# A fused gated long convolution and ternary feed-forward kernel: joined last projection step, swapped projection order, deferred gate store, halved last chunk

**Trace summary.** How to read it: one execution, slowest core, us unless ns; L and a number is a source line. 1 busy time by engine, 2 the same in 40 slices (tenths; PEclk the granted TensorE clock), 3 DMA queues, 4 the chain that set the end, 5 groups by cost and what they waited for, 6 DMA issues and landing times.

```text
span 845.3 us, 24948 instructions
## 1 busy us (share of the span) xinstructions
PE 814.5 (96%) x9280; PEld 684.4 (81%) x9281; DVE 604.0 (71%) x992; ACT 542.2 (64%) x861; POOL 195.5 (23%) x235
## 2 busy tenths in 40 slices
PE   7899999999999979999999999999999999999997
PEld 3588888888888757788888888888888888888997
DVE  7989899999899754556565656556646656667997
ACT  6989899989989854455555555544444444444773
POOL 4944565565565000000100011000000000100000
PEclk9999999999999989999999999999999999999999
DMA  8863423422421558688868788678888877951896
GB/s 227 236 235 123 177 101 109 188 100 103 182 113 74 168 189 188 145 176 164 196 154 185 156 183 200 143 160 190 192 143 182 185 178 131 220 109 43 223 320 232
DMA packets 90541, 141.99 MB, mean 168 GB/s; under 512 B 12845, under 2 KB 70590, under 8 KB 89470
## 3 DMA queue, kind: packets, MB, share of 16 engines
q1 hardware_dynamic: 72846, 101.80, 50.3%
q0 software_dynamic: 7728, 28.05, 10.4%
q10 hardware_dynamic: 9920, 11.54, 4.1%
HBM read 97.39 MB, written 43.97 MB: 167 GB/s over the span
## 4 chain that ended last, share of the span: by engine, by line
PE 53%; DVE 5%; issue 4%; DVEq 0%
PE pp L1451 15%; PE py L1470 14%; PE pf L1420 12%; PE pf L1426 3%; PE py L1438 2%; PE py L1510 2%; DVE pp L1200 2%; DVE GC L1210 1%; DVE xb L1210 1%; PE pp L467 1%; PE pp L469 1%; PE pp L468 1%; PE pf L467 1%; PE pf L468 1%; PE pf L469 1%
## 5 line engine op out<-in xcount | busy, mean ns | idle before, releaser
L1344 ACT ACTIVATE r_hi<-r 128x512 fp32r<-128x512 f32 x128 | 80.8, 632 | 126.3 <-DVE r L1215 126.3
L1339 ACT ACTIVATE r<-pf,fscale 128x512 f32<-128x512 f32 x128 | 88.0, 688 | 103.1 <-PE pf L1426 102.1
L1470 PEld LDWEIGHTS py<-vwin,lead 64*64 64x64 f32 x5120 | 133.6, 133 | 24.6 <-issue 24.6
L1470 PE MATMUL py<-vwin,lead 64*64 64x128 f32 (+4 forms) x5120 | 147.8, 266 | 1.1 <-issue 1.1
L1420 PE MATMUL pf<-tokens,split_a 128*128 (+1 forms) x512 | 139.5, 394 | 0.7 <-issue 0.7
L1451 PE MATMUL pp<-wproj,r_hi 128*128 128x256 f32 x512 | 134.7, 296 | 4.9 <-DVE GC L1210 1.8
L1220 DVE TENSOR_TENSOR r_lo<-r,r_hi 128x512 fp32r<-128x512 f32 x128 | 88.1, 689 | 67.2 <-ACT r_hi L1344 67.1
L1451 PE MATMUL pp<-wproj,r_lo 128*128 128x256 f32 x512 | 126.9, 281 | 1.1 <-issue 1.1
L1451 PEld LDWEIGHTS pp<-wproj,r_hi 128*128 128x128 f32 x512 | 96.2, 188 | 21.9 <-issue 8.7
L508 POOL TENSOR_SCALAR lead<-lead,norms 128x256 f32<-128x256 f32 x64 | 110.2, 1732 | 3.9 <-POOL norms L502 3.4
L705 DVE SCALAR_TENSOR_TENSOR xc<-ctrls,taps,xc 128x512 f32<-128x512 f32 x128 | 96.5, 792 | 17.9 <-ACT xc L806 17.0
(11 more groups left out here) (212 smaller groups left out, 1622.6 us busy)
## 6 DMA issues: line engine op xcount, KB each, us to landing
lead<-filters SPq DMA_DIRECT2D x128, 320.0 KB, 6.2
xnT_hbm<-split_b SPq DMA_DIRECT2D x30, 512.0 KB, 3.8
tokens<-xnT_hbm POOLq DMA_DIRECT2D x30, 512.0 KB, 4.7
lead<-in_attn_x SPq DMA_DIRECT2D x16, 512.0 KB, 3.9
gc_hbm<-xc SPq DMA_DIRECT2D x16, 512.0 KB, 2.6
GC<-gc_hbm SPq DMA_DIRECT2D x32, 256.0 KB, 6.2
out<-GC ACTq DMA_DIRECT2D x15, 512.0 KB, 7.4
GC<-in_attn_x POOLq DMA_DIRECT2D x9, 512.0 KB, 7.6
```

The source lines that it names most:

```text
L1339: act.activation(r[j][:, :], pf[:, j, :], ACT.Relu, scale=fscale[:, m:m + 1]).then_inc(relu_done, 1)
L1344: act.activation(r_hi[j][:, :], r[j][:, :], ACT.Copy).then_inc(r_hi_done, 1)
L1470: last = pe.matmul(py[g % 2][q * BW:(q + 1) * BW, side, l, :, A:NB], tile[rows, q * PAIR + l, j * BW:(j + 1) * BW], vwin[g % 2][rows, q, l ...
```

**Timings so far.**

| what | value |
|---|---|
| median of 3 runs | 844.11 us (843.82 to 844.96) |
| the profiled execution, its own time | 846.87 us |
| its span | 845.3 us |
| PE busy | 814.5 us (96%) |
| DVE, ACT busy | 604.0 us (71%), 542.2 us (64%) |
| PEclk in 40 slices | 9 in all slices but slice 15 (295.9 to 317.0 us), which has 8 |
| `L1451` PE `pp<-wproj,r_hi` | 134.7 us busy, 4.9 us idle before, of that 1.8 us released by DVE `GC` L1210 |
| `L806` ACT `xc<-ctrls,taps` | 49.9 us busy, 2.1 us idle before, of that 2.0 us released by a DMA `gc_hbm<-xc` |

**Task.**

```python
def gated_control(u, kw, kb, gw, gb):           # kernel of 3 taps, per channel
    xc = depthwise_conv(u, kw) + kb
    return xc * sigmoid(xc @ gw + gb)

xn = layernorm(x)
proj = xn @ in_proj_w + in_proj_b               # 768 columns: v, ctrl 0, ctrl 1
v = proj[..., :256]
for i in range(2):
    v = fft_conv(v, filter_i)                   # a causal convolution over 2048 tokens
    v = v * gated_control(proj[..., (i + 1) * 256:(i + 2) * 256], ...)
attn = v @ out_proj_w + out_proj_b
h = bitlinear(xn, w_fc) + gate * (xn @ v.T @ fast_b.T @ u.T)     # 1024 hidden
ffn = bitlinear(relu(h) ** 2, w_proj)           # ternary weights times a scale
out = x + attn + ffn
```

**Modification.** It does five things.

- In the last step (s0 = NCH) the second gates use the other control buffer, `ctrl[0]`, in place of `xc`, and ScalarE runs that step by a function of its own: four first taps, four high halves, four sigmoids, the transposed gates. TensorE runs each set of gates by high halves first, as each comes, and then by low halves; its filler matmuls ahead of them are 5 and not 7.
- The last store of the second gates is issued by the mixing block's SyncE at its start. GpSimd's load of `srow` and ScalarE's loop wait for it there.
- In a group, `fc(2g)` comes before the first down projection and not behind it.
- The last chunk of the end is gated, and split into high and low, in two halves of 256 tokens; its output projection starts with the first half.
- Its sum and its store are made in three pieces (2, 1 and 1 tiles of 128 tokens) and not in two halves.

```diff
@@ -602,9 +602,15 @@
 
             return row.rearrange("p (b j) -> p b j", j=BW)
 
-        def mixed(c):
-
-            return xc_blocks[:, :, c, :] if c < KT else blocks(xc[:, c, :])
+        def second_gates(s0):
+
+            return ctrl[NCH % 2][:, KT:2 * KT, 0:CH] if s0 == NCH else xc[:, KT:2 * KT, :]
+
+        tail.append(second_gates(NCH))
+
+        def mixed(c, s0):
+
+            return xc_blocks[:, :, c, :] if c < KT else blocks(second_gates(s0)[:, c - KT, :])
 
         def tapped(buffer, c, k):
 
...
@@ -644,9 +650,9 @@
                     load_ahead[1](sp)
                     sp.wait_ge(gate_mm, 4 * NCH + KT)
                     load_ahead[2](sp)
-                if back:
+                if back and front:
                     wait_alone(sp, gc_done, 4 * s + 4, sp_passed)
-                    sp.dma_start(gc2_hbm[bass.ds(s - 1, 1)].rearrange("c p k t -> (c p) k t"), xc[:, KT:2 * KT, :]).then_inc(gc2_saved, 16)
+                    sp.dma_start(gc2_hbm[bass.ds(s - 1, 1)].rearrange("c p k t -> (c p) k t"), second_gates(s0)).then_inc(gc2_saved, 16)
                 if s0 < 0:
                     store_weights(sp)
 
...
@@ -831,6 +837,27 @@
                         act.wait_ge(stored, 16 * STORES)
                     to_V(lambda out, rows: act.activation(out, rows, ACT.Copy), act, s, s0, parity)
 
+                def transposed_gates():
+                    pk = (s0 - 1) % 4
+                    act.activation(GC1[:, :, bass.ds(batch(act, s - 1, s0 - 1), 1), TB * pk:TB * pk + TB].rearrange("p c n a -> p c (n a)"),
+                                   pn[:, :, :].rearrange("p i c -> p c i"), ACT.Copy).then_inc(gc1_stored, 1)
+
+                def last_gates():
+                    act.wait_ge(xc_ready, 4 * s)
+                    act.wait_ge(gcT_mm, s)
+                    for c in range(4):
+                        first_tap(c)
+                    act.wait_ge(gate_mm, 4 * s)
+                    for c in range(4):
+                        high(c)
+                    for c in range(4):
+                        sigmoid(c)
+                    act.wait_ge(gcT_mm, s + 1)
+                    transposed_gates()
+
+                if s0 == NCH:
+                    last_gates()
+                    return
                 if back:
                     act.wait_ge(gcT_mm, s)
                 first_tap(0)
...
@@ -929,28 +954,44 @@
                     pe.wait_ge(xc_split, 4 * s - 4 + KT * o + KT)
                     for co in range(KT):
                         c = KT * o + co
-                        if front:
-                            pe.wait_ge(ctrl_copied, 4 * s + c + 1)
-                        else:
-                            pe.wait_ge(gc_done, 4 * s - 4 + c + 1)
+                        pe.wait_ge(ctrl_copied, 4 * s + c + 1)
                         for k in range(KT):
                             ws = slice(co * P, (co + 1) * P)
                             last = split_mm(pe, pc[:, c, :], (Wgate[0][:, KT * o + k, ws], Wgate[1][:, KT * o + k, ws]),
                                             (xcs[o][0][:, k, :], xcs[o][1][:, k, :]), k == 0, k == KT - 1)
                         last.then_inc(gate_mm, 1)
+                def last_gates(o):
+                    def passes(co, k, w, x, start=False, stop=False):
+                        c, ws = KT * o + co, slice(co * P, (co + 1) * P)
+                        return pe.matmul(pc[:, c, :], Wgate[w][:, KT * o + k, ws], xcs[o][x][:, k, :], start=start, stop=stop)
+
+                    for k in range(KT):
+                        pe.wait_ge(xc_hi_done, 4 * s - 4 + KT * o + k + 1)
+                        for co in range(KT):
+                            if k == 0:
+                                pe.wait_ge(gc_done, 4 * s - 4 + KT * o + co + 1)
+                            passes(co, k, 0, 0, start=k == 0)
+                            passes(co, k, 1, 0)
+                    for k in range(KT):
+                        pe.wait_ge(xc_split, 4 * s - 4 + KT * o + k + 1)
+                        for co in range(KT):
+                            last = passes(co, k, 0, 1, stop=k == KT - 1)
+                            if k == KT - 1:
+                                last.then_inc(gate_mm, 1)
+
                 if s0 == NCH:
                     pe.wait_ge(flag_step, 12)
                     tail.append(pe.value_load(flag[0:1, 0:1], min_val=0, max_val=1))
                     pe.wait_ge(xn_split, NCH)
                     pe.wait_ge(gcT_mm, NCH)
-                    for _ in range(7):
+                    for _ in range(5):
                         pe.matmul(pT[:, 0, :], ident[:, :], Wvs[:, 0, :, :].bitcast(F32).rearrange("p k c -> p (k c)"), start=True, stop=True)
                 if back:
-                    gates(0)
+                    (gates if front else last_gates)(0)
                 if ahead and s0:
                     next_transposed()
                 if back:
-                    gates(1)
+                    (gates if front else last_gates)(1)
                     pe.wait_ge(gc_done, 4 * s + KT)
                     if front:
                         pe.wait_ge(v_stored, 2 * s + 2)
...
@@ -1044,6 +1085,12 @@
         Gs = GC1[:, :, :, :].rearrange("p (b c) n a -> p b c (n a)", b=SIDES)
         kept = GC1[:, :, :, :].rearrange("p c n a -> p (c n a)")[:, 0:KEPT * TT * D].rearrange("p (c i d) -> p c i d", i=TT, d=D)
 
+        PIECES = ((0, 2), (2, 3), (3, TT))
+
+        def parts(p):
+
+            return [slice(0, CH)] if p < NCH - 1 else [slice(0, CH // 2), slice(CH // 2, CH)]
+
         def kept_sum(j):
             return kept[:, bass.ds(j, 1), :, :].rearrange("p c i d -> p (c i) d")
 
...
@@ -1061,6 +1108,7 @@
 
         @block.sync
         def _(sp):
+            sp.dma_start(gc2_hbm[NCH - 1], tail[0]).then_inc(gc2_saved, 16)
             sp.sem_inc(group_mm, 2)
             sp.sem_inc(near_mm, 2)
             for i in range(2):
...
@@ -1151,10 +1199,11 @@
                 pool.dma_start(xf_hbm[bass.ds(it, 1)].rearrange("c p i d -> (c p) i d"), xb[:, :, :]).then_inc(xf_saved, 16)
 
             pool.dma_start(bo_row[:, :], bass.AP(out_b.tensor, 0, [[0, P], [1, D]])).then_inc(bo_in, 16)
-            pool.dma_start(srow[:, :], bass.AP(scales.tensor, 0, [[0, P], [1, D]])).then_inc(srow_in, 16)
             pool.wait_ge(first_in, 32)
             pool.wait_ge(y_out, 3)
             load_xn(1, 1)
+            pool.wait_ge(gc2_saved, 16 * NCH + 16)
+            pool.dma_start(srow[:, :], bass.AP(scales.tensor, 0, [[0, P], [1, D]])).then_inc(srow_in, 16)
             load_xb(0, True)
 
             def advance(c, i):
...
@@ -1230,11 +1279,15 @@
             def gated(p):
                 dve.wait_ge(yT_mm, p + 1)
                 dve.wait_ge(gc2_loaded[p % GATES], (p // GATES + 1) * (16 * KT))
-                dve.tensor_tensor(blocks(yg[p % 2]), pT[p % 2].rearrange("p t k j -> p k t j"), blocks(gc2[p % GATES]), ALU.mult).then_inc(yg_ready, 1)
+                for part in parts(p):
+                    ts = slice(part.start // BW, part.stop // BW)
+                    dve.tensor_tensor(blocks(yg[p % 2])[:, :, ts, :], pT[p % 2].rearrange("p t k j -> p k t j")[:, :, ts, :],
+                                      blocks(gc2[p % GATES])[:, :, ts, :], ALU.mult).then_inc(yg_ready, 1)
 
             def yg_low(p):
-                dve.wait_ge(yg_hi_done, p + 1)
-                dve.tensor_tensor(ygs[p % 2][1], yg[p % 2], ygs[p % 2][0].bitcast(F32), ALU.subtract).then_inc(yg_split, 1)
+                for n, part in enumerate(parts(p)):
+                    dve.wait_ge(yg_hi_done, p + n + 1)
+                    dve.tensor_tensor(ygs[p % 2][1][:, :, part], yg[p % 2][:, :, part], ygs[p % 2][0][:, :, part].bitcast(F32), ALU.subtract).then_inc(yg_split, 1)
 
             def summed(p):
                 buf = sums[p % KEPT]
...
@@ -1298,10 +1351,10 @@
                 summed(p - 2)
                 yg_low(p)
             summed(NCH - 2)
-            for h in range(2):
-                part = slice(h * TT // 2, (h + 1) * TT // 2)
+            for h, piece in enumerate(PIECES):
+                part = slice(*piece)
                 buf = sums[(NCH - 1) % KEPT][:, part, :]
-                dve.wait_ge(out_mm, NCH + 2 + h)
+                dve.wait_ge(out_mm, NCH + 2 + min(h, 1))
                 dve.wait_ge(sum_loaded[NCH - 1 - KEPT], 16 * KT)
                 dve.tensor_tensor(buf, po[(NCH - 1) % 2][:, part, :], buf, ALU.add).then_inc(out_ready, 1)
 
...
@@ -1360,15 +1413,17 @@
 
             window(0, 0, 0, 0)
             rank_high(0)
+            act.wait_ge(gc2_saved, 16 * NCH + 16)
             for order in range(ORDERS):
                 with act.Fori(0, ITERS - 1) as m:
                     body(order, m, m + ITERS * order, False)
                 body(order, ITERS - 1, ITERS * order + ITERS - 1, True)
 
             def high(c, i):
-                act.wait_ge(yg_ready, c + 3)
                 act.wait_ge(out_mm, c + 1)
```

(37 more changed lines are left out.)

**Outcome.** New time over old: 0.9963, so close to no change.

| what | before | after |
|---|---|---|
| median, measured together | 845.15 us (843.71 to 847.9, 11 runs) | 841.42 us (840.4 to 844.72, 11 runs) |
| ratio | | 0.9963, 95% interval 0.9946 to 0.998 |
| the profiled execution | 846.87 us, span 845.3 | 842.48 us, span 840.8 |

The change made the kernel 3.7 us faster by the medians (the interval allows 1.7 to 4.6), 4.5 us by the two spans. 9.7 us were forecast, and the time lies outside the range of 831.5 to 839 us. The forecast started from 844.1 us, the median of three runs; measured together with the changed kernel the one before took 845.15, so 1.0 us of the distance between 834.4 and 841.42 lies in the starting point.

What follows compares the result with a forecast made beforehand. TensorE was taken to set the time for most of the kernel (814.5 us busy of 845.3), with short waits in three places. 844.1 - 4.5 (projection step) - 4.5 (group order) - 0.7 (end) = 834.4 us, range 831.5 to 839.

Steps and rivals of the forecast that it cites:

- The projection step: Last projection step: taps 2 and 3, written to another buffer, follow taps 0 and 1; mixing's first matmul some 4.5 us earlier.
- The order of the groups: Mixing, each iteration's second group: up projection first covers the wait for VectorE's add, about 0.34 us; 4.5 us counted in all.
- another wait: Mixing iterations: some other wait may take part of the new order's 5 us, so 4.5 us was counted.
- The store moves to the next block's start, where its users come later: Last store of the second gates, issued at the mixing block's start; its users come later, and no cost was counted.
- The end: Last chunk: splitting gives TensorE perhaps 0.4 us, the shorter last addition and its smaller store 0.3 us; 0.7 us together.
- The clock: Granted clock's fall in slice 15: shorter idles may avoid it (about 1.5 us more), or it falls later (as much less).

**Why the forecast had the direction and missed the size.**

The forecast was a sum of three savings, 4.5 us in the last projection step, 4.5 in the order of the groups and 0.7 at the end: 834.4 us. The change made the kernel 3.7 us faster (841.42 us against 845.15, ratio 0.9963, interval 0.9946 to 0.998).

**Main cause of the outcome.** The two larger savings exist, but the order is worth only half of what was forecast, and the kernel's end, which was to win 0.7 us, lost 1.8 in the traces. The last projection step takes 5.2 us less, from its first filler matmul to the mixing's first matmul 14.76 us instead of 19.95; and with the up projection ahead of the down projection an iteration of the mixing takes 28.65 us instead of 28.80. With the old order put back alone the kernel took 844.21 us and an iteration 28.80: the order is worth 2.1 us by the iterations, 2.8 by the medians. In the two traces 7.7 us are won, 5.2 in the projection step and 2.5 in iterations 2 to 15. Against them stand 1.8 us that the end lost behind the last addition, 0.5 us of the first mixing iteration (30.0 to 31.4 us in the five traces with the deferred store beside the load, 30.9 before), and 0.9 us by which the stages ahead happened to be later in the trace after; 4.5 us are left. With the old order back, what is left of the change is worth 1.0 us by the medians (844.21 against 845.21, ratio 0.9989, interval 0.9975 to 1.0003), though the mixing starts 4.4 us earlier in its trace and that span is 2.6 us shorter: 0.85 of that is lost at the end, 1.0 in the ninth iteration and 0.3 in the first, the latter two with a spread between runs of the same size or more. The losses were read from the traces; no run took the end's away, so its share of the medians is not shown. One more microsecond of the miss lies in the starting point: the forecast subtracted from 844.1 us, and beside the changed kernel the one before took 845.15.

**The projection step: right.** Taps 2 and 3 were to be written to another buffer, so that they need not wait for the store of the previous gates, with the mixing some 4.5 us earlier. They start at 296.06 us instead of 300.26, and the mixing at 308.61 instead of 312.94: 4.33 us. The forecast took it for granted that this reaches the end.

**The order of the groups, "the loss is about 0.34 us", 4.5 us counted in 15 iterations: the first step that failed.** VectorE's add had to empty the bank before the down projection could begin, and the up projection was to cover this. The wait was there and was removed (3.4 us in all in the trace before, none after), but each iteration gained 0.14 us and not 0.34. To begin with, the wait cost 0.31 us: the group with it took 6.93 us and the one ahead of it 6.62. The group with the wait got 0.19 us shorter, 6.74 instead of 6.93, where one without any wait takes 6.64. The next limit stands 0.1 us behind: the same add delays VectorE's square and low halves of the group's second tile, done at 466.70 us, and the second down projection starts at 466.76. With VectorE's scaling left out (one run) this group takes 6.64 us and the iteration 28.54, which shows that VectorE's lateness was the rest. Three groups with the new order pay 0.02 us each besides, the one with the wait among them: the up projection right behind the convolution takes 1.29 us instead of 1.16, and the down projection behind it saves only 0.11 of that. The forecast set off 0.5 us of 5 for "another wait"; what VectorE does next after the add was not looked at. Of the 2.50 us of iterations 2 to 15, 0.54 come from the second, where the trace before has one convolution of 2.70 us in place of 2.28; with the old order put back that iteration took 28.82 us against 29.22, so 0.40 of it is not the order's.

**"The store moves to the next block's start, where its users come later": wrong, yet nearly free.** ScalarE had its next work behind this store. The store was issued beside the load of 1 MB of weights, took 9.2 us to land, and ScalarE waited 6.99 us for it and TensorE was idle for 2.18 us. With the load issued behind the wait the store landed in 3.2 us, ScalarE's wait fell to 1.34 us and TensorE's went, but the kernel took 843.19 us (839.83 to 846.52), no faster than with them: TensorE then waited 4.4 us for filters, and the first iteration took 33.71 us instead of 31.39. With the store issued in the projection step, as before, the kernel took 842.89 us, with the same waits for filters, and the mixing started 0.9 us later behind the fillers. The likely reading is that the transfers of the first iteration together are its limit, and that the store only decided where the wait shows; no run thinned them out. That a store and a load from two engines' instructions share their time agrees with the Trainium skill, "DMA: Bandwidth & Descriptors", section "Issuing engines are not separate DMA queues": DMAs begun by different engines run on the same 16 DMA engines and interleave. The numbers here are 9.2 us beside the load and 3.2 without it.

**The end, "0.7 us": it lost 1.8, the second step that failed.** The forecast counted 0.4 us for TensorE, since the last chunk is split in halves, and 0.3 for a shorter last addition and its smaller store; the rest of the way out behind the last addition had no term. TensorE's wait of 0.63 us ahead of the last projection is gone, as foreseen, but the fourteen chunks ahead of it take 0.74 us more, 55.20 us instead of 54.46, for a reason that stays open. And the output left later behind the last addition, 5.55 us from there to the end against 3.8 (4.5 to 5.55 in seven traces with the halved last chunk). Of this 0.70 us is that the last store could be issued only 0.74 us behind the last addition (0.04 before), because the chunk's first issue took 1.64 us instead of 0.39; and 1.09 us is the last store's landing, 4.16 us instead of 3.07. In that time one DMA engine first carried an instruction fetch of 16 KB (836.87 to 838.66), and its share of the store came right behind, with the other fifteen idle. In all seven traces this last share starts within 0.02 us of the end of such a fetch; before, it did not stand behind one. The kernel ends only when the last share has landed; by the Trainium skill, "DMA: Bandwidth & Descriptors", section "Why a DMA increments its semaphore by 16 and not by 1", all the engines that carry a transfer have to report before its data is there, and the trace agrees: the landing is recorded at 840.15, 0.45 us behind that one engine's last packet and 2.6 us after the bulk was through. From this landing to the span's end it is 0.65 us, as before. The third piece is not the cause: with two pieces the kernel took 841.75 us, the first issue 1.19 us and the last store 4.34 to land. Nor are the fetches due at ScalarE's places: with 48 more instructions there the first came 0.88 us ahead of TensorE's last matmul, against 0.86, and the second 2.42 us behind it, against 2.69. Which engine's they are, and why the first issue takes 1.2 to 1.6 us, stays open. What all seven traces share is that this issue begins 0.35 to 0.37 us behind the issue of a store of 512 KB, where before it was 0.96, and that it ends 0.7 to 0.9 us behind the end of an earlier 16 KB fetch. A fetch by itself does not hold an issue: before, one of 0.39 us (840.11 to 840.50) lay inside a fetch (839.47 to 841.20).

**The clock.** It was to be avoided (1.5 us more) or to fall later (as much less). By the granted clock it did neither: the granted clock of TensorE falls partly to its lower level, 1.2 GHz, in both. Windows of before and of after (columns: window, its us, busy us of PE, PEld, DVE, ACT, POOL, then the granted clock as a share of 2.4 GHz, busy share of the 16 DMA engines, GB/s):

```profile
306.00:309.00 3.00, 3.00 (x10) 2.40 (x9) 1.17 (x2) 0.66 (x1) 0.00 (x0) 0.60 0.06 19
309.00:312.00 3.00, 1.83 (x10) 1.30 (x9) 0.69 (x1) 1.69 (x2) 0.00 (x0) 0.83 0.00 0
312.00:315.00 3.00, 2.06 (x16) 1.15 (x20) 1.51 (x4) 1.77 (x5) 1.35 (x2) 0.73 1.00 320
315.00:318.00 3.00, 3.00 (x77) 2.85 (x70) 0.68 (x1) 1.36 (x5) 0.00 (x0) 0.70 0.77 296
318.00:321.00 3.00, 2.34 (x10) 1.48 (x9) 0.39 (x1) 0.69 (x1) 0.00 (x0) 1.00 0.30 36
```
```profile
306.00:309.00 3.00, 0.85 (x7) 0.54 (x5) 1.98 (x5) 1.99 (x5) 0.62 (x1) 1.00 0.32 34
309.00:312.00 3.00, 2.77 (x52) 2.22 (x53) 1.50 (x3) 1.44 (x4) 0.18 (x1) 0.72 0.79 232
312.00:315.00 3.00, 3.00 (x45) 2.45 (x37) 0.00 (x0) 0.00 (x0) 0.00 (x0) 0.71 0.82 307
315.00:318.00 3.00, 0.82 (x3) 0.50 (x2) 0.00 (x0) 0.57 (x2) 0.00 (x0) 0.85 0.56 75
318.00:321.00 3.00, 3.00 (x37) 2.13 (x39) 1.54 (x3) 2.24 (x6) 1.03 (x2) 0.58 0.66 153
```

What is missing to 1.00, times 3 us, sums to 3.4 us before (0.40, 0.17, 0.27, 0.30, 0) and to 3.4 after (0, 0.28, 0.29, 0.15, 0.42). The dip only moved, from the gates' matmuls into the first convolutions (the first takes 3.94 us after and 3.43 before; at the full clock one takes 2.28). TensorE is idle in a part of these windows, so the 3.4 us are not the time that the dip cost in either.

**What to carry to other kernels.**

A wait of 0.3 us that one engine's operation causes can be worth half of that, as here: before counting it, find the second thing that this engine's delay holds up (here the square and the low halves, 0.1 us behind) and what the new neighbours in the order cost (0.02 us a group). Where a stage begins with many transfers, removing one engine's wait for one of them may only move the wait, as in the first iteration here; compare the iteration's length, not the wait. Computing that ends earlier at the kernel's end is not yet a kernel that ends earlier: read the time from the last operation to the last landing on its own. And a term of about nothing can be two that cancel: a split made for the last chunk won 0.6 us there and went with 0.7 us more in the chunks ahead, which have no split.

**What the runs showed of the hardware.**

- The first store of the last chunk took 1.64, 1.19, 1.25, 1.27, 1.39, 1.29 and 1.19 us to issue in the seven traces of the changed kernel and its variants, with two pieces or three, and 0.39 before. The others of the chunk took 0.4 to 0.5.
- The instruction fetches of 16 KB in the last 8 us of the eight traces took 0.9 to 1.8 us each, and in the seven with the halved last chunk the last store's last packets begin within 0.02 us of the end of one; that store landed in 3.5 to 4.3 us, against 3.07 before. The Trainium skill, "Runtime: NRT & Kernel Launch", section "Instruction fetch mechanics", has the same size of block, fetched over a DMA queue of the sequencer's own, and calls the cost of crossing a block "mostly hidden". That is the cost to the engine whose instructions they are; what the traces here show is data on one DMA engine coming behind a fetch.
- A store of the gates landed 2.6 us after its issue in the median, 3.2 us at the mixing's start without the load beside it, and 9.2 us beside a load of 1 MB; that load took 6.1 us.
- The up projection's matmuls took 1.29 us right behind the convolution of 64 by 64 matmuls and 1.16 us behind the down projection.
